# First block of tokens through all eight weight chunks alone, then the second

**Profiler page.** One profiled execution on the slowest core, in us unless ns is written; L12 is line 12 of the kernel. 1 busy time (PEld: TensorE's weight loads), 2 busy tenths in 40 slices (PEclk: granted clock), 3 DMA queues, 4 the chain that ended last, 5 costly groups with the idle time before them and its releaser, 6 DMA issues.

```text
span 524.2 us, 8115 instructions; the slowest of 8 cores (521.4 to 524.2 us)
## 1 busy us (share of the span) xinstructions
PE 513.5 (98%) x2584; PEld 244.4 (47%) x2584; DVE 269.3 (51%) x366; ACT 185.2 (35%) x289; POOL 193.0 (37%) x293
## 2 busy tenths in 40 slices
PE   7999899999999999999999999999999999999997
PEld 7644464444444444444444444444444444444443
DVE  4436644554436554684365767678644743641023
ACT  3521421322124613323513424263624624721311
POOL 3932222344331222231212343373255435435431
PEclk9999999999999999999999999999999999999999
DMA  7999425447874674553327469778336036112012
GB/s 199 139 189 207 93 61 102 121 67 128 175 154 100 171 162 144 129 167 75 105 97 198 65 118 190 134 145 179 60 130 187 6 122 165 37 80 82 0 59 103
DMA packets 46697, 63.45 MB, mean 121 GB/s; under 512 B 27968, under 2 KB 28224, under 8 KB 46656
## 3 DMA queue, kind: packets, MB, share of 16 engines
q1 hardware_dynamic: 36000, 44.05, 28.5%
q0 software_dynamic: 10368, 18.88, 24.8%
q10 hardware_dynamic: 288, 0.01, 0.0%
HBM read 60.83 MB, written 14.68 MB: 144 GB/s over the span
## 4 chain that ended last, share of the span: by engine, by line
PE 87%; DMA 8%; POOL 3%; DVE 1%; issue 1%; ACT 0%; SPq 0%; DVEq 0%; POOLq 0%; ACTq 0%
PE pp L234 45%; PE pp L290 21%; PE pp L266 11%; PE pp L280 11%; DMA wA<-w_attn 6%; POOL wA L594 2%; DMA xin<-x 1%; DVE xhatT L350 1%; POOL rstd L587 0%; PE pp L214 0%; DVE rs L456 0%; POOL nmr L589 0%; DVE bst L341 0%; DVE x L458 0%; ACT aa L507 0%
## 5 line engine op out<-in xcount | busy, mean ns | idle before, releaser
L234 PE MATMUL pp<-xhatT,wA 128*128 128x512 bf16 (+1 forms) x1328 | 278.9, 371 | 3.4 <-DMA wA<-w_attn 2.0
L234 PEld LDWEIGHTS pp<-xhatT,wA 128*128 128x128 bf16 x1328 | 129.2, 98 | 150.9 <-issue 6.2
L634 POOL TENSOR_TENSOR y<-kk,sg 128x512 bf16<-128x512 f32 x32 | 42.8, 1338 | 103.4 <-DVE kk L384 103.4
L290 PE MATMUL pp<-wF_v,ksq 128*128 128x512 bf16 (+1 forms) x264 | 58.0, 373 | 0.0
L290 PE MATMUL pp<-wF_r,xr 128*128 128x512 bf16 x256 | 58.0, 379 | 0.0
L280 PE MATMUL pp<-xk,wF_k 128*128 128x512 bf16 x256 | 55.9, 379 | 0.0
L266 PE MATMUL pp<-wo,y 128*128 128x512 bf16 x256 | 55.9, 379 | 0.0
L415 DVE TENSOR_TENSOR rs<-pp,rs 128x512 f32<-128x512 f32 x30 | 20.5, 690 | 68.7 <-PE pp L290 68.7
L364 DVE TENSOR_TENSOR kk<-pp,kk 128x512 f32<-128x512 f32 x32 | 22.1, 689 | 56.3 <-PE pp L234 30.1
L664 POOL TENSOR_TENSOR xf<-xf,rs 128x512 f32<-128x512 f32 x24 | 31.4, 1310 | 51.2 <-DVE rs L415 51.2
L513 ACT ACTIVATE sg<-pp 128x512 f32<-128x512 f32 x32 | 19.1, 598 | 85.3 <-PE pp L234 85.3
(11 more groups left out here) (40 smaller groups left out, 350.3 us busy)
## 6 DMA issues: line engine op xcount, KB each, us to landing
wA<-w_attn POOLq DMA_DIRECT2D x40, 256.0 KB, 7.1
xin<-x SPq DMA_DIRECT2D x16, 512.0 KB, 6.0
x<-x SPq DMA_DIRECT2D x16, 512.0 KB, 5.4
out<-x SPq DMA_DIRECT2D x15, 512.0 KB, 3.0
xf<-out SPq DMA_DIRECT2D x12, 512.0 KB, 5.0
out<-xf SPq DMA_DIRECT2D x12, 512.0 KB, 3.3
wo<-w_out POOLq DMA_DIRECT2D x8, 256.0 KB, 6.8
wF_k<-w_ffn POOLq DMA_DIRECT2D x8, 256.0 KB, 6.8
```

The lines of the kernel that those rows point to most:

```text
L234: ins = pe.matmul(bank(name, b, c)[:, lo:hi], wA[:, c, m, kc * 128:(kc + 1) * 128], xhatT[:, b % 2, kc, lo:hi], start=(kc == 0), stop=(kc ...
L290: ins = pe.matmul(bank(name, b, i)[:, :hi - lo], src[:, kc, t * 128:(t + 1) * 128], w[:, kc * D + lo: kc * D + hi], start=(kc == 0), stop= ...
L634: po.tensor_tensor(y2[:, y2_slot(b, c), :], kk[:, u % 2, :], sg[:, u % 2, :], OP.mult).then_inc(y2_done, 1)
```

**Old kernel.**

- time, median of 3 runs: 529.0 us (528.7 to 529.34)
- the profiled execution: its own time: 525.76 us
- its span, slowest core (core 5): 524.2 us; the eight cores 521.4 to 524.2 us
- busy share of the span: TensorE 98%, VectorE 51%, GpSimd 37%, ScalarE 35%
- granted TensorE clock: 0.999 to 1.000 on every core
- chain that ended last: TensorE 87%, DMA 8%, GpSimd 3%
- one unit in steady state (from one key copy of ScalarE to the next, 137.70 and 146.34 us): 8.64 us
- pair of blocks 0 and 1 ends, output projection begins: 161.56 us
- TensorE's waits for weights, by core 0 to 7: 0.8, 1.1, not listed, 0.8, 0.8, 2.0, not listed, not listed us

**Computes.**

```python
x = x + attn(layernorm(x))      # x: (8, 2048, 1024) float32
x = x + ffn(layernorm(x))
# attn: x = rmsnorm(x, gamma)
#   q, k, v, g = x @ wq, x @ wk, x @ wv, x @ wg;  a = sigmoid(x @ wa)
#   y_t = a_t * y_(t-1) + k_t * v_t                # scan over the tokens
#   return (q * y * silu(g)) @ wo
# ffn: xr, xk = mixes of x and x shifted by one token (mu_r, mu_k)
#   return sigmoid(xr @ W_r) * (square(relu(xk @ W_k)) @ W_v)
```

**Change tried.**

`FIRST` becomes 8, so the order of units is block 0 with chunks 0 to 7, then block 1 with chunks 0 to 7. The 15 weight loads of chunks 5 to 7, issued before after the fifth to twelfth unit, are issued after units 0, 1 and 2, five each. The four tiles of block 1's x are asked for when the weights (5,2), (6,0), (6,3) and (7,1) have landed, in place of (1,4), (2,2), (3,0) and (3,3); the norms of block 1 move to the units (0,5), (0,6) and (0,7), and its first two turns into unit (0,7). The output matrix is loaded after units 9 to 13. The four reloads of block 0's x for the residual wait for the ends of units (1,4) to (1,7), in place of (0,5), (1,5), (0,6) and (1,6).

```diff
--- before.py
+++ after.py
@@ -17,22 +17,20 @@
 EPS = 1e-5
 MATS = ("k", "v", "a", "q", "g")
 PAD = 16
-
-FIRST = 5
-PAIR = ([(0, c) for c in range(FIRST)] + [(1, c) for c in range(FIRST)]
-        + [(b, c) for c in range(FIRST, NCH) for b in range(2)])
-
-
-NORM = {1: {(0, 2): (0, 1), (0, 3): (2,)},
-        2: {(1, 2): (0,), (1, 3): (1,), (1, 4): (2,), (0, 5): (3,)},
+FIRST = NCH
+PAIR = [(b, c) for b in range(2) for c in range(NCH)]
+
+
+NORM = {1: {(0, 5): (0, 1), (0, 6): (2,)},
+        2: {(1, 2): (0,), (1, 3): (1,), (1, 4): (2,), (1, 5): (3,)},
         3: {(2, 1): (0,), (2, 2): (1,), (2, 3): (2, 3)}}
-APPLY = {1: {(0, 3): (0, 1), (0, 4): (3,)},
+APPLY = {1: {(0, 6): (0, 1), (0, 7): (3,)},
          2: {(1, 3): (0,), (1, 4): (1,), (1, 7): (2, 3)},
          3: NORM[3]}
 
 
-FEED = {4: 1, 5: 2, 6: 1, 7: 2, 8: 2, 9: 1, 10: 2, 11: 2, 12: 2}
-FEED_OUT = {8: 1, 9: 1, 10: 1, 11: 1, 12: 1, 13: 2, 14: 1}
+FEED = {0: 5, 1: 5, 2: 5}
+FEED_OUT = {9: 1, 10: 2, 11: 2, 12: 2, 13: 1}
 
 
 FEED_FFN = {1: 3, 2: 3, 3: 4, 4: 3, 5: 3, 6: 3, 7: 2}
@@ -617,10 +615,10 @@
         root(1, 0, 2)
         load_weights(0, 4)
         root(1, 0, 3)
-        for c in range(1, FIRST):
+        for c in range(1, 5):
             for m in range(5):
                 load_weights(c, m)
-        attn = iter([(c, m) for c in range(FIRST, NCH) for m in range(5)])
+        attn = iter([(c, m) for c in range(5, NCH) for m in range(5)])
         out = iter(range(8))
         ffn = iter(range(24))
         for b, c in UNITS:
@@ -720,14 +718,14 @@
 
         for t in range(NT):
             load_x(0, t)
-        for t, (c, m) in enumerate(((1, 4), (2, 2), (3, 0), (3, 3))):
+        for t, (c, m) in enumerate(((5, 2), (6, 0), (6, 3), (7, 1))):
             sp.wait_ge(w_in[c, m], 16)
             next_x(1, t)
         for t in range(NT):
             over(1, t)
             next_x(2, t)
         for t in range(NT):
-            over(t % 2, 5 + t // 2)
+            over(1, 4 + t)
             reload(0, t)
         for t in range(NT):
             turn(1, 2, t)
```

**Estimate beforehand.** The prediction took TensorE, busy 98% of the span at full clock, to bound the kernel. Its terms, -0.8 + 1.0 + 0.2 = +0.4 us on 529.0 us, gave 529.4 us, between 528.0 and 531.5.

**Effect.** Change in run time: +0.75%.

The changed kernel takes 533.1 us (median of 6 runs) beside 529.2 us for the kernel before on the same chip: ratio 1.0075, 95% interval 1.0061 to 1.0088, so 4 us slower. One of the six runs of each kernel fell in a slower state of the chip and is left out of every ratio. Its profiled execution took 532.94 us; the spans of its cores are 527.5 to 531.4 us, core 6 the slowest, with mean granted clocks of 0.986 to 0.995. The profiled execution of before took 525.76 us, 3.4 us less than that kernel's own median here, so the two spans don't differ by the change alone.

What follows compares the result with a forecast made beforehand.

Steps and rivals of the forecast that it cites:

- weights: TensorE's waits for weights, up to chunk 7's third matrix: about 1.2 of 2.0 us stays, so 0.8 us gained.
- late x tile: Fourth x tile, asked for one group ahead of chunk 7's third matrix, lands near 84 us: 1 us added.
- late transposes: Third block's transposes queue behind a reload waiting until 161.6 us; scalings begin near 171 us; 0.2 us added for contention.
- That TensorE bounds the kernel and only its waits can change the time: Whole kernel: TensorE is busy 98% of the span at full clock, products unchanged, so only old or new waits count.

**Why the prediction was wrong.**

The forecast was 529.4 us, within 528.0 to 531.5, as the sum -0.8 (weights) + 1.0 (late x tile) + 0.2 (late transposes). Measured were 533.1 us beside 529.2, a ratio of 1.0075. **The main cause is the third block's transposes, issued too late to have the tiles scaled by gamma ready when the output projection ends: the eighth of the matmuls that read them started 3.1 us late.** Undoing only that in the changed kernel, by letting the four reloads go one unit earlier, gave 525.78 us beside 525.64, ratio 1.0004 (0.9994 to 1.0014); moving only the fourth reload's wait to the end of blocks 0 and 1 in the kernel before gave 1.0051 (1.0035 to 1.0067). The changed kernel repeated on another chip gave 1.0052 (1.0032 to 1.0072), 2.6 us, and that is what this cause is shown to explain; the rest of the 4 us is open (see below).

**That TensorE bounds the kernel and only its waits can change the time: right as to waits, incomplete as to clock.** The work is the same. But the clock isn't a constant of the kernel: it can fall behind a wait. The eight matmuls that read the scaled tiles came one by one, 0.61 us apart, in place of 0.216. At the end of this stuttering group or right behind it, the mean over a slice of 2.5 us fell to between 0.50, which is 1.2 GHz, and 0.63 on five of eight cores in the first trace (the profiled execution of the changed kernel beside the 533.1 us), and likewise on two of eight when the changed kernel was run again. There the slowest core ran at a mean of 0.66 over 177.5 to 182.5 us, which is 5 x 0.34 = 1.7 us of clock on top of a group whose eighth matmul came 2.7 us late. The Trainium skill (TensorE: Matmul & The Clock Gate, Part 1) has this gate between 1.2 and 2.4 GHz set by how busy the array has lately been; the traces agree, since the low level stands only at the stutter, behind the wait near 90 us, in the start and at the very end. The prediction had no term for it.

**The weights, -0.8 us: right in direction, too timid, from a misread landing.** It estimated that the last load would land near 83.5 us, 1.2 us behind the time at which chunk 7's third matrix is read, and so that 1.2 of the 2.0 us of waits would stay. The last load did land at 82.3 to 84.9 us. But it isn't the third matrix of chunk 7, it is the fifth. The load of 58.3 us that the estimate took for the 25th is the 23rd in the trace of before (58.32 us; the 25th landed at 60.83), and the 38th, which that reader needs, landed at 78.3 to 80.7 us after the change. No core of the changed kernel waits for weights at all. What that is worth stands in no run by itself: issuing the weights early in the old order gave 0.9996 (0.9986 to 1.0006), but left waits of 0.3 to 1.9 us.

**The late fourth x tile, +1.0 us: the right mechanism, with a size that varies from run to run.** It was to land near 84 us and landed at 82.6 to 85.1. The longest wait for turned tiles was 0.6 us before. It was 1.5 and 1.6 us on two cores and 0.6 on the rest in the first trace, 0.6 to 1.7 us when the changed kernel was run again, 0.6 to 2.4 us with the reloads moved earlier, where the whole came out even with before, and 1.5 to 2.7 us on all cores in the run with two transposes ahead, which was 0.28% (1.5 us) slower with no wait for the scalings left. It accounts for none of the slowest core's loss in the first trace, where that core waited 0.6 us as before.

**The late transposes, +0.2 us: this is the step that failed.** It said that, by their own pace, the eight scalings would begin near 171 us, just ahead of their reader, and put 0.2 us on the contention with the reload of block 0's x. Against the reader: before, they began 175.38 - 168.17 = 7.2 us ahead of it; the prediction left 4.4; measured were 177.08 - 176.56 = 0.5. The scalings come every 0.61 us and the matmuls want one every 0.216. The first matmul started 0.87 us behind the first scaling (177.43 - 176.56), so the lead must be some 0.87 + 7 x 0.4 = 3.7 us. The forecast lead was 0.7 us above that, the real one about 3.1 below it. Of the 3.9 us between forecast and fact, 2.4 lie in the first transpose, which shared the queue with the 512 KB reload issued just ahead of it and took 5.64 instead of 3.3 us, and 1.2 in the last, behind which ScalarE stood 4.64 us instead of 3.43; what slowed that one is open, as the reload had landed by then. TensorE started on its eighth operand 3.1 us late, and the clock fell behind it.

Both halves of that step matter, and the runs part them. With the reload put behind the transposes, which still waited for the end of blocks 0 and 1, the first transpose took 3.2 to 4.4 us and the lead was 3.4 to 3.8 us on seven of eight cores, which lost 0.3 us at most; the one with a slow last transpose had 1.6 us and was the slowest, and the time was 1.0042 (1.0020 to 1.0064). With two transposes issued ahead of that end and the reload beside the other two, no core waited. So the late start spends the slack of 7.2 - 3.7 = 3.5 us; the contention, or any slow transpose, then finds none. The prediction treated "just ahead" as free, on one core's typical durations, though the slowest of eight cores sets the time.

**What stays open.** The changed kernel repeated gave 1.0052 (1.0032 to 1.0072), where the first measurement gave 1.0075 (1.0061 to 1.0088); the two intervals overlap. The first trace differs in a clock of 0.81 on six cores between 27 and 87 us and on all eight between 190 and 210 us, and none of the later profiles has it, that of the changed kernel included. On the slowest core of the first trace it cost about 5 us. The other timed runs of the changed kernel there show mean clocks of 0.985 to 0.995 by core, where those of the experiments show 0.992 to 1.000, so they most likely had it too. The kernel before took 529 us on that first chip against 525.6 to 527.0 us beside the experiments, so it may well have had some 3 us of the same, but it was not traced there. That the changed kernel had more of it, as an effect of the late scalings or of anything else in the change, is not shown. The Trainium skill (TensorE: Matmul & The Clock Gate, Part 1) describes a peak-current limiter that takes a whole die to 13/16 (81.2%) once three of its cores run dense matmuls, and holds it while the load lasts. The level agrees with the 0.81 here; the rest doesn't, as all eight cores run dense matmuls in every trace, most traces stay at 1.00 but for short stretches at 0.50, and in the first trace cores 2 and 3 showed it for 15 us while cores 0 and 1 of their die had 1.00.

**What to carry to other kernels.**

A queue's program in order is a schedule: when one entry gets a later wait, list all that stands behind it and compare the new lead of each over its reader with what it needs. Where a consumer takes pieces faster (0.216 us) than the producer makes them (0.61 us), the lead has to cover the whole difference, 2.8 us for eight pieces here, on top of the first piece's 0.87, and "just in time" by typical durations was late on one of eight cores. A wait of TensorE costs more than its length when the clock falls behind it, 1.7 us more here.

**What was not expected of the hardware.**

- A DMA transpose issued right behind a 512 KB load on the same queue landed after 4.8 to 6.0 us in the first trace, by core; with that load put behind, after 3.2 to 4.4 us.
- On five of eight cores the clock fell to 1.2 GHz while or right after seven matmuls had started 0.61 us apart, though TensorE never stood still for more than 0.4 us. On cores 0 and 2 the same seven were followed by no fall.
- One kernel gave ratios of 1.0075 and 1.0052 on two chips, with 0.81 of the clock for 4 to 15 us at a time in the one trace and never in the other; in the first, cores 2 and 3, 4 and 5, and 6 and 7 fell together.
